# Group norm's last step moved behind the residuals, the q and k projections moved later on TensorE, and the value projection put behind the last pair's products

## The chip, the cores and the metric

One core of a Trainium2 chip runs the whole program. The metric is the device time of one execution in microseconds (us), the median over the runs. Lower is better.

## What is computed

The input is a batch of 32 images of 16 x 16 positions with 96 channels, in fp32. The reference, cut to what matters:

```
# 1: window attention on the group norm of x (8 x 8 windows, 12 heads of 8)
qkv = windows(_gn(x)) @ w_qkv + b_qkv
attn = softmax(q @ k^T * SCALE);  x = x + (attn @ v) @ w_proj + b_proj
# 2: attention without softmax over a channel-channel product, on the layer norm
fk, fv = feature_map(k), feature_map(v)
A = (fk^T @ fv) * gauss;  attn = A - lambda_full * A
t = x + (q @ attn) @ proj_w + proj_b
# 3: four experts with a top-2 gate, on the layer norm
masked = top2(softmax(ln(t) @ gate_w + gate_b))
h = gelu(ln(t) @ w1[e] + b1[e]);  y[e] = h @ w2[e] + b2[e]
out = t + sum_e masked[e] * y[e]
```

The function `_gn` is a group norm with 32 groups of 3 channels over all positions of an image.

## The kernel before

The program has two stages. The first, some 350 us long, does parts 1 and 2 and the gate for 16 blocks of two images (`NB = 16`, a block is 512 positions, or four pairs of windows). The second, from about 391 us on, does the experts in 16 tiles of 512 positions. The change touches only the first.

The first stage is a software pipeline that is written by hand. The function `schedule` calls `iteration` once for each b from 0 to 16, for each engine, and every engine has its own `iteration` that lists its steps in a fixed order. Engines are in order: a step that waits holds everything behind it on its engine. Inside iteration b, five blocks are under way at once:

- `norm`, block b + 2 (b = 0 to 13): transposing the input (`x_transpose`, L650), the statistics of the group norm on VectorE (L1191 to L1212), its last step `gn_apply` (L1220, two instructions, writes `xh`), and the projections to q and k on TensorE (`q_proj` L663, `k_proj` L667). Each projection writes the same PSUM bank (`qk_ps`). ScalarE takes a bf16 first part of it (`first_part`, L1017), VectorE subtracts that (`rest_of`, L1228), and only then may the next projection write the bank: `k_proj` waits for `q_rest`.
- `project`, block b + 1 (b = 0 to 14): `second_part` (L1021) and `third_part` (L1234) of q and k, a way through DRAM that packs them by head, and the value projection `v_proj` (L677, in two halves) with its copy `copy_v` (L1029).
- `attend`, block b (b = 0 to 15), for each pair p of windows: `scores_of` (L690), the row maxima on VectorE (`maxima` L1242, `max_parts` L1250 and L1252), their transpose (`max_transpose`, L699), the copy into q (`pack_max`, L1036), `shifted_scores` (L711), the exponential on ScalarE (`exp_probs`, L1044), and `pv` (L728), which multiplies with the values.
- `tail_a`, block b - 1 (b = 1 to 16): `pv` of the last pair, its normalisation, the first attention's projection `y0` (L757), `residual1` with the layer norm's statistics (L1268 to L1276), `norm1` (L1283), `h1_transpose` (L764), `copy_h1T` (L1063) and the first half of `kv` (L773).
- `tail_b`, block b - 2 (b = 2 to 16): the second half of `kv`, the features, the second attention up to `y1` (L799), `residual2` (L1310 to L1319), `norm2` (L1327), `h2_transpose` (L806), `copy_h2T` (L1083) and the gate's product (L812).

So iterations 2 to 13 have all five, iteration 14 has no `norm`, iteration 15 neither `norm` nor `project`, iteration 16 only the two tails. In iterations 0 and 1 TensorE fills the place of a missing tail step with products that nothing reads (`stand_in`, L848). ScalarE's order around the change is: exp_probs 2, first_part of q, pack_max 3, copy_h2T, first_part of k, copy_h1T, and in the next iteration the two second parts, exp_probs 3, and so on. It isn't changed. What orders the steps beside these lists are semaphores, such as these:

```
def max_transpose(k, u, p):
    pe.wait_ge(max_part2, done + 1)      # max_parts of the same pair, on VectorE
def q_proj(k, u):
    pe.wait_ge(xh_ready, nth(k, u))      # gn_apply
def k_proj(k, u):
    pe.wait_ge(q_rest, nth(k, u))        # rest_of q, on VectorE
```

Of the kernel before, what the change touches and what calls it, by code (L numbers as in the profile page):

```python
# [72 lines left out]
def build(nc, x, w0, b0, wp0, bp0, w1a, b1a, wp1, bp1, lk1, lv1, lk2, lv2, gw, gb, ew1, eb1, ew2, eb2, out):  # L73
    with ExitStack() as ctx:
# [308 lines left out]
        def after(k, u, n):  # L383

            return k + (u + n) // 2, (u + n) % 2
# [259 lines left out]
        def _(pe):  # L645
# [198 lines left out]
            def stand_in(count):  # L844


                for _ in range(count):
                    pe.matmul(ps[:, TAIL_B, :].rearrange("p (n t) -> p n t", t=TP), ident_b[:, :],  # L848
                              ident_b[:, :].unsqueeze(1).broadcast_to([128, 4, TP]), start=True, stop=True)

            def iteration(k, u, norm, project, attend, tail_a, tail_b):
                n, j, a, b = after(k, u, 2), after(k, u, 1), after(k, u, -1), after(k, u, -2)

                def when(there, step, *args):
                    if there:
                        step(*args)
                    elif attend and project and norm:
                        stand_in({kv: 4, attn_sum: 4, attn_times_proj: 2, fold: 2, y1: 5, h2_transpose: 2, gate: 3, pv: 3,
                                  oT1: 3, oT2: 3, y0: 5, h1_transpose: 2}[step])

                when(attend, scores_of, k, u, 0)
                when(project, v_proj, *j, 0)
                when(tail_a, pv, *a, 3)
                when(tail_b, kv, *b, 1)
                when(attend, scores_of, k, u, 1)
                when(project, v_proj, *j, 1)
                when(attend, max_transpose, k, u, 0)
                when(tail_a, oT1, *a, 0)
                when(norm, x_transpose, *n)
                when(tail_b, attn_sum, *b)  # L870
                when(attend, scores_of, k, u, 2)
                when(attend, shifted_scores, k, u, 0)
                when(tail_a, oT1, *a, 1)
                when(tail_b, attn_times_proj, *b)
                when(norm, gmean, *n)
                when(attend, max_transpose, k, u, 1)
                when(attend, scores_of, k, u, 3)
                when(tail_b, fold, *b)
                when(norm, gvar, *n)
                when(attend, shifted_scores, k, u, 1)  # L880
                when(tail_a, oT2, *a)
                when(tail_b, y1, *b)
                when(attend, max_transpose, k, u, 2)
                when(tail_a, y0, *a)
                when(attend, pv, k, u, 0)
                when(attend, pv, k, u, 1)
                when(attend, shifted_scores, k, u, 2)
                when(norm, q_proj, *n)
                when(attend, pv, k, u, 2)
                when(attend, max_transpose, k, u, 3)  # L890
                when(tail_b, h2_transpose, *b)
                when(norm, k_proj, *n)
                when(tail_a, h1_transpose, *a)
                when(tail_b, gate, *b)
                when(attend, shifted_scores, k, u, 3)
                when(tail_a, kv, *a, 0)

# [22 lines left out]
            pe.wait_ge(wq1T_copied, 1)  # L920
            pe.wait_ge(lam_col_copied, 1)
            schedule(pe, iteration)


# [262 lines left out]
        def _(dve):  # L1187
# [218 lines left out]
            def iteration(k, u, norm, project, attend, tail_a, tail_b):  # L1406
                n, j, a, b = after(k, u, 2), after(k, u, 1), after(k, u, -1), after(k, u, -2)

                drained = tail_a and not attend

                def when(there, step, *args):
                    if there:
                        step(*args)

                when(project, third_part, *j, 0)
                when(attend, maxima, k, u, 0)
                when(project, third_part, *j, 1)
                when(tail_b, features, *b, 0)
                when(attend, max_parts, k, u, 0)
                when(attend, maxima, k, u, 1)  # L1420
                when(tail_b, features, *b, 1)
                when(drained, gate_shift, 0)
                when(tail_a, normalise, *a, 0)
                when(attend, max_parts, k, u, 1)
                when(tail_b, mask_attn, *b)
                when(drained, gate_softmax, 0)
                when(norm, gn_stats_of, *n)
                when(attend, maxima, k, u, 2)
                when(norm, gn_spread_of, *n)
                when(attend, max_parts, k, u, 2)  # L1430
                when(not tail_a, weight_second_parts)
                when(tail_a, normalise, *a, 1)
                when(norm, gn_var_of, *n)
                when(tail_b, copy_fold, *b)
                when(drained, gate_compare, 0)
                when(attend, maxima, k, u, 3)
                when(norm, gn_apply, *n)
                when(tail_b, residual2, *b)
                when(tail_a, residual1, *a)
                when(attend, max_parts, k, u, 3)  # L1440
                when(tail_b, norm2, *b)
                when(norm, rest_of, *n, 0)
                when(tail_a, norm1, *a)
                when(drained, gate_rank, 0)
                when(norm, rest_of, *n, 1)
                when(tail_b, copy_gate, *b)
                when(drained, gate_shares, 0)
# [65 lines left out]
            rest_of(0, 1, 1)  # L1513
            pad_keys(1)
            schedule(dve, iteration)


# [115 lines left out]
```

## Time and profile before

| | |
|---|---|
| median of 3 runs | 672.3 us (671.5 to 674.24) |
| the profiled execution | 674.24 us, its span 672.5 us |
| TensorE (PE) matmuls | 611.3 us busy, 91% of the span, 6952 of them |
| weight loads (PEld) | 444.8 us, 66% |
| VectorE (DVE) | 529.2 us, 79% |
| ScalarE (ACT) | 491.1 us, 73% |
| GpSimd (POOL) | 79.5 us, 12% |
| DMA | 63.36 MB, q1 takes 40.0% of 16 engines |
| mean granted clock of TensorE | 0.96 |

The span is the time between the first and the last instruction that the profiler saw. The busy shares are means over both stages and say little about either. The first stage is best read from the timeline of one iteration, where each row gives the start, the length, the engine, the line, what is written from what, and in brackets the idle time just before the row with what ended it. A row may merge several instructions; a matmul in fp32 counts as two. The rows are kept in a section below.

### The profile page before, as it was taken

The page shows a single profiled execution, that of the slowest core. Times are in us where ns is not written, and L with a number is a line of the kernel's source. Part 1 is how long each engine was busy: PE and PEld are TensorE (multiplying, and loading weights), DVE is VectorE, ACT ScalarE, POOL GpSimd, SP SyncE. Part 2 cuts the span into 40 slices and gives each one's busy share as a digit, 9 for nine tenths or more (in the row PEclk, how much of TensorE's full clock was granted, in tenths as well). Part 3 has the DMA queues.
Part 4 walks back from the last instruction along what each step waited for, and adds up shares of the span by engine and source line. Part 5 has one row for each costly group of instructions (what it writes and reads, how often), then busy time and mean ns, then how long its engine had stood idle before and what let it go on. Part 6 is the DMA issues. An engine that isn't in the chain of part 4 may idle for free.

```text
span 672.5 us, 18288 instructions
## 1 busy us (share of the span) xinstructions
PE 611.3 (91%) x6952; PEld 444.8 (66%) x6952; DVE 529.2 (79%) x1383; ACT 491.1 (73%) x843; POOL 79.5 (12%) x132
## 2 busy tenths in 40 slices
PE   2589999999999999999989698899999999999995
PEld 1245677877777877777767575566666666666663
DVE  6566789888888888888754865888888888888885
ACT  1545777777777777777744265799999999999983
POOL 6000121112221012221011301300000000000000
PEclk9999999999999999999967667999999999999999
DMA  4745545444455434454410321334344433334430
GB/s 95 167 114 91 119 97 132 108 103 93 110 114 123 114 83 113 114 114 112 106 24 1 72 73 26 83 94 102 96 99 98 95 94 95 94 95 102 98 84 23
DMA packets 56113, 63.36 MB, mean 94 GB/s; under 512 B 35993, under 2 KB 46811, under 8 KB 54491
## 3 DMA queue, kind: packets, MB, share of 16 engines
q1 hardware_dynamic: 56026, 62.21, 40.0%
q8 instruction: 55, 0.90, 0.6%
q14 instruction: 32, 0.25, 0.1%
HBM read 40.02 MB, written 12.71 MB: 78 GB/s over the span
## 4 chain that ended last, share of the span: by engine, by line
PE 63%; DVE 22%; issue 7%; ACT 3%; POOL 2%; POOLq 1%; DVEq 0%; ACTq 0%
PE ps L841 8%; PE ps L842 6%; PE ps L820 6%; PE ps L818 6%; PE ps L819 6%; PE ps L773 4%; DVE neg_max L1242 3%; PE ps L833 3%; PE ps L667 3%; PE ps L848 2%; PE ps L690 2%; PE ps L711 2%; PE ps L728 2%; PE ps L812 2%; PE ps L783 2%
## 5 line engine op out<-in xcount | busy, mean ns | idle before, releaser
L1550 DVE TENSOR_TENSOR hidden_part<-hidden,hidden_part 128x512 fp32r<-128x512 f32 x192 | 129.7, 689 | 42.2 <-ACT hidden_part L1163 37.1
L1162 ACT ACTIVATE hidden<-ps,up_bias 128x512 f32<-128x512 f32 x192 | 132.5, 690 | 29.2 <-PE ps L842 28.8
L1163 ACT ACTIVATE hidden_part<-ps,up_bias 128x512 fp32r<-128x512 f32 x192 | 131.0, 683 | 0.0
L841 PE MATMUL ps<-in_a,up_a 128*128 128x512 f32 x192 | 83.9, 437 | 0.0
L818 PE MATMUL ps<-hidden_part,down_part 128*96 128x512 f32 x192 | 76.6, 399 | 0.9 <-DVE hidden_part L1550 0.8
L842 PE MATMUL ps<-in_b,up_b 128*128 128x512 f32 x192 | 76.7, 400 | 0.0
L820 PE MATMUL ps<-hidden_part,down_part 128*96 128x512 f32 x192 | 76.2, 397 | 0.0
L819 PE MATMUL ps<-hidden_part,down_part 128*96 128x512 f32 x192 | 75.6, 394 | 0.0
L1242 DVE TENSOR_REDUCE neg_max<-ps 128x12 f32<-128x768 f32 x64 | 60.6, 948 | 18.4 <-PE ps L690 16.7
L1044 ACT ACTIVATE probs<-ps 128x768 f32<-128x768 f32 x64 | 51.5, 804 | 28.5 <-PE ps L711 28.5
L1036 ACT ACTIVATE q_packed<-ps 24x768 bf16<-24x768 bf16 x64 | 51.4, 803 | 12.3 <-PE ps L699 10.6
L841 PEld LDWEIGHTS ps<-in_a,up_a 128*128 128x128 f32 x192 | 36.6, 191 | 20.7 <-issue 12.0
L728 PEld LDWEIGHTS ps<-probs,v_heads 128*32 128x32 f32 x1536 | 31.5, 112 | 16.2 <-ACT probs L1044 13.4
L728 PE MATMUL ps<-probs,v_heads 128*32 128x64 f32 x1536 | 39.4, 225 | 1.9 <-ACT probs L1044 1.8
L842 PEld LDWEIGHTS ps<-in_b,up_b 128*128 128x128 f32 x192 | 36.9, 192 | 5.6
L820 PEld LDWEIGHTS ps<-hidden_part,down_part 128*96 128x96 f32 x192 | 31.1, 162 | 13.6
L819 PEld LDWEIGHTS ps<-hidden_part,down_part 128*96 128x96 f32 x192 | 31.2, 162 | 12.9
L690 PE MATMUL ps<-k_split,q_packed 96*64 96x128 bf16 x768 | 35.3, 230 | 4.3 <-DVE neg_max L1242 3.5
L818 PEld LDWEIGHTS ps<-hidden_part,down_part 128*96 128x96 f32 x192 | 31.3, 163 | 11.7 <-DVE hidden_part L1550 3.2
L1228 DVE TENSOR_TENSOR rest_room<-ps,parts_room 96x512 f32<-96x512 f32 x32 | 21.8, 680 | 20.3 <-ACT parts_room L1017 20.3
L690 PEld LDWEIGHTS ps<-k_split,q_packed 96*64 96x64 bf16 x768 | 24.6, 114 | 18.8 <-issue 11.1
L1017 ACT ACTIVATE parts_room<-ps 96x512 bf16<-96x512 f32 x32 | 19.0, 593 | 24.6 <-PE ps L667 12.8
(170 smaller groups left out, 1178.1 us busy)
## 6 DMA issues: line engine op xcount, KB each, us to landing
mix_rows<-mix_dram SPq DMA_DIRECT2D x16, 768.0 KB, 5.4
parts_dram<-parts_room SPq DMA_DIRECT2D x32, 288.0 KB, 2.6
q_packed<-parts_dram SPq DMA_DIRECT2D x16, 288.0 KB
k_split<-parts_dram SPq DMA_DIRECT2D x32, 144.0 KB
in_c<-in_a SPq DMA_DIRECT2D x64, 64.0 KB, 4.5
x_in<-in_x SPq DMA_DIRECT2D x64, 48.0 KB, 4.2
q_packed<-parts_dram SPq DMA_DIRECT2D x16, 192.0 KB
k_split<-parts_dram SPq DMA_DIRECT2D x32, 96.0 KB
```

The source lines that it names most:

```text
L690: last = pe.matmul(s_ps[w2 * T:(w2 + 1) * T, hp // 3, 2 * (hp % 3):2 * (hp % 3) + 2, :], q_packed[u][0:KROWS, hp, w * T:(w + 1) * T], k_sp ...
L728: last = pe.matmul(o_ps[g * VW:(g + 1) * VW, r * NIT + at:r * NIT + at + T], v_heads[u][:, w, hp, :], probs[p % 2][:, hp, w2 * T:(w2 + 1) ...
L818: pe.matmul(out, w_parts[0], x_parts[0], start=start, stop=False)
L819: pe.matmul(out, w_parts[1], x_parts[0], start=False, stop=False)
L820: return pe.matmul(out, w_parts[0], x_parts[1], start=False, stop=stop)
L841: pe.matmul(up_bank(u, n), up_a[:, e, cols], in_a[u][:, :], start=False, stop=False)
L842: pe.matmul(up_bank(u, n), up_b[:, e, cols], in_b[u][:, :], start=False, stop=True).then_inc(up_ready, 1)
L1044: act.activation(probs[p % 2][:, :, :].rearrange("p (b h) t -> p b (h t)", b=2), pT_ps, ACT.Exp, scale=SCALE).then_inc(probs_ready, 1)
L1162: act.activation(hidden[n % 4][:, :], up_bank(u, n), ACT.Gelu, bias=bias).then_inc(hidden_ready, 1)
L1163: act.activation(hidden_parts[n % 4][0][:, :], up_bank(u, n), ACT.Gelu, bias=bias)\
L1242: dve.tensor_reduce(neg_max[:, :].rearrange("p (b h) -> p b h", b=2), s_ps, AX.X, ALU.max, negate=True)\
L1550: dve.tensor_tensor(hidden_parts[n % 4][1][:, :], hidden[n % 4][:, :], hidden_parts[n % 4][0][:, :].bitcast(F32), ALU.subtract).then_inc(h ...
```

## The change

Three steps are put at other places of two lists; no instruction is added, removed or altered, and no semaphore changes. ScalarE, GpSimd and the DMA queue keep their order.

```diff
@@ TensorE's iteration @@
                 when(attend, scores_of, k, u, 0)
+                when(tail_a, pv, *a, 3)
                 when(project, v_proj, *j, 0)
-                when(tail_a, pv, *a, 3)
                 when(tail_b, kv, *b, 1)
...
                 when(attend, shifted_scores, k, u, 2)
-                when(norm, q_proj, *n)
                 when(attend, pv, k, u, 2)
                 when(attend, max_transpose, k, u, 3)
+                when(norm, q_proj, *n)
                 when(tail_b, h2_transpose, *b)
-                when(norm, k_proj, *n)
                 when(tail_a, h1_transpose, *a)
                 when(tail_b, gate, *b)
+                when(norm, k_proj, *n)
                 when(attend, shifted_scores, k, u, 3)
@@ VectorE's iteration @@
                 when(attend, maxima, k, u, 3)
-                when(norm, gn_apply, *n)
                 when(tail_b, residual2, *b)
                 when(tail_a, residual1, *a)
+                when(norm, gn_apply, *n)
                 when(attend, max_parts, k, u, 3)
                 when(tail_b, norm2, *b)
                 when(norm, rest_of, *n, 0)
                 when(tail_a, norm1, *a)
```

On TensorE, behind the third `shifted_scores` (L711) of an iteration with both tails, the instructions stand as follows, with what the first of each step waits for. L728 is `pv`, L699 `max_transpose` 3, L663 `q_proj`, L806 `h2_transpose`, L667 `k_proj`, L764 `h1_transpose`, L812 the gate:

```order
 L711 MATMUL ps<-q_packed,k_split 64x64 x23
+L728 MATMUL ps<-probs,v_heads 32x64 [waits o_copied,v_copied,probs_ready]
+L728 MATMUL ps<-probs,v_heads 32x64 x11
+L699 MATMUL ps<-ident_b,neg_max_parts 24x128 [waits probs_ready,max_part2]
 L663 MATMUL ps<-xh,wqk 96x512 [waits xh_ready]
-L728 MATMUL ps<-probs,v_heads 32x64 [waits o_copied,v_copied,probs_ready]
-L728 MATMUL ps<-probs,v_heads 32x64 x11
-L699 MATMUL ps<-ident_b,neg_max_parts 24x128 [waits probs_ready,max_part2]
 L806 MATMUL ps<-ident,h 96x128 [waits h2_ready]
 L806 MATMUL ps<-ident,h 96x128 x3
-L667 MATMUL ps<-xh,wqk 96x512 [waits q_rest]
 L764 MATMUL ps<-ident,h 96x128 [waits h1_ready]
```

The q projection now stands behind a transpose that waits for `max_part2`, and the k projection, which stood ahead of `h1_transpose`, stands behind it and the gate.

On VectorE, behind `maxima` 3 (L1242) of such an iteration, L1220 is `gn_apply`, L1310 to L1319 `residual2`, L1268 to L1276 `residual1`, and L1250 and L1252 `max_parts` 3:

```order
 L1242 TENSOR_REDUCE neg_max<-ps 128x12
-L1220 TENSOR_SCALAR xh<-xT,gn_mean,gn_rstd 96x256 x2
 L1310 TENSOR_TENSOR t_all<-ps,t_0 128x384
 L1314 BN_STATS ln_stats<-t_all 128x6 x4
...
 L1271 BN_STATS ln_stats<-t_1 128x6 x4
 L1276 BN_AGGR ln_mv<-ln_stats 128x2 x4
+L1220 TENSOR_SCALAR xh<-xT,gn_mean,gn_rstd 96x256 x2
 L1250 CAST neg_max_parts<-neg_max 128x12
 L1252 TENSOR_TENSOR neg_max_parts<-neg_max,neg_max_parts 128x12
```

The group norm's last step moved past both residuals and now stands right ahead of `max_parts` 3.

On TensorE, behind the first `scores_of` (L690) of an iteration, the value projection (L677) and the last pair's `pv` (L728) change places:

```order
 L690 MATMUL ps<-k_split,q_packed 64x128 x11
+L728 MATMUL ps<-probs,v_heads 32x64 [waits v_copied,probs_ready]
+L728 MATMUL ps<-probs,v_heads 32x64 x11
 L677 MATMUL ps<-wqkv,xh 64x48 [waits k_rest]
 L677 MATMUL ps<-wqkv,xh 64x48 x7
-L728 MATMUL ps<-probs,v_heads 32x64 [waits v_copied,probs_ready]
-L728 MATMUL ps<-probs,v_heads 32x64 x11
 L773 MATMUL ps<-wqkv,h1T 128x192 [waits gate_copied,h1T_copied]
```

The products that wait for the exponential of pair 3 now stand ahead of the projection that does not.

## Rows read from the trace of the kernel before

**Rows 1.** The page, part 2: the granted clock in 40 slices of the span.

```profile
PEclk9999999999999999999967667999999999999999
```

**Rows 2.** Timeline of VectorE from 212.9 us, in iteration 8.

```profile
212.91 0.72 DVE L1220 TENSOR_SCALAR xh<-xT,gn_mean,gn_rstd 96x256 f32<-96x256 f32 x2
...
213.55 0.55 DVE L1310 TENSOR_TENSOR t_all<-ps,t 128x384 f32<-128x384 f32 x1
...
215.34 0.53 DVE L1268 TENSOR_TENSOR t<-ps,x_res 128x384 f32<-128x384 f32 x1
...
217.04 0.14 DVE L1250 CAST neg_max_parts<-neg_max 128x12 bf16<-128x12 f32 x1
...
217.35 1.04 DVE L1327 TENSOR_SCALAR h<-t_all,ln_mv,ln_rstd 128x96 f32<-128x96 f32 x4
...
218.30 0.68 DVE L1228 TENSOR_TENSOR rest_room<-ps,parts_room 96x512 f32<-96x512 f32 x1
...
218.91 1.03 DVE L1283 TENSOR_SCALAR h<-t,ln_mv,ln_rstd 128x96 f32<-128x96 f32 x4
```

**Rows 3.** Timeline of TensorE in the same stretch, one row for each step that the sum uses.

```profile
212.33 1.03 PE L799 MATMUL ps<-fold_w,h1T 97*128 97x96 f32 x8
...
215.53 0.57 PE L711 MATMUL ps<-q_packed,k_split 120*64 120x64 bf16 x24
...
216.03 1.10 PE L663 MATMUL ps<-xh,wqk 97*96 97x512 f32 x2
...
217.06 0.63 PE L728 MATMUL ps<-probs,v_heads 128*32 128x64 f32 x22
...
218.44 0.64 PE L806 MATMUL ps<-ident,h 128*96 128x128 f32 x4 [0.73 <-DVE h L1327]
...
220.00 0.64 PE L764 MATMUL ps<-ident,h 128*96 128x128 f32 x4
...
220.47 0.95 PE L812 MATMUL ps<-gate_w,h2T 97*128 97x4 f32 x8
```

**Rows 4.** Timeline of ScalarE at the end of the same iteration.

```profile
220.17 0.59 ACT L1017 ACTIVATE parts_room<-ps 96x512 bf16<-96x512 f32 x1 [0.46 <-PE ps L667]
...
220.67 0.59 ACT L1063 ACTIVATE h1T<-ps 96x512 f32<-96x512 f32 x1
```

**Rows 5.** Timeline from the end of one iteration into the next, ScalarE and TensorE.

```profile
200.45 0.59 ACT L1063 ACTIVATE h1T<-ps 96x512 f32<-96x512 f32 x1
...
201.63 0.92 PE L773 MATMUL ps<-wqkv,h1T 97*128 97x192 f32 x4
201.98 0.79 ACT L1044 ACTIVATE probs<-ps 128x768 f32<-128x768 f32 x1
...
202.47 0.53 PE L690 MATMUL ps<-k_split,q_packed 96*64 96x128 bf16 x12
...
202.83 0.62 PE L677 MATMUL ps<-wqkv,xh 97*64 97x48 f32 x16
...
203.38 0.65 PE L728 MATMUL ps<-probs,v_heads 128*32 128x64 f32 x24
...
204.15 0.66 ACT L1029 ACTIVATE v_heads<-ps 64x192 f32<-64x192 f32 x2 [0.38 <-PE ps L728]
```

**Rows 6.** Timeline of TensorE, end of iteration 14, which has no projections.

```profile
338.13 0.54 PE L728 MATMUL ps<-probs,v_heads 128*32 128x64 f32 x18 [0.91 <-ACT probs L1044]
...
339.42 0.64 PE L806 MATMUL ps<-ident,h 128*96 128x128 f32 x4 [0.64 <-DVE h L1327]
340.64 0.65 PE L764 MATMUL ps<-ident,h 128*96 128x128 f32 x4 [0.59 <-DVE h L1283]
```

**Rows 7.** Timeline of TensorE, iteration 15: its first scores and first two `pv`.

```profile
343.95 0.85 PE L690 MATMUL ps<-k_split,q_packed 96*64 96x128 bf16 x12
...
361.60 1.82 PE L728 MATMUL ps<-probs,v_heads 128*32 128x64 f32 x48
```

**Rows 8.** Windows: stretch, its length, busy time (count) of PE, PEld, DVE, ACT, POOL, then PEclk, DMA share, GB/s.

```profile
342.00:343.00 1.00, 1.00 (x27) 0.95 (x27) 0.17 (x1) 0.38 (x1) 0.00 (x0) 0.84 0.00 0
```

## The prediction

> **What bounds the kernel now.** The page's busy shares came first, then the clock by slices, the chain of waits over two iterations, and the timeline of one iteration. The stage of experts has none of the moved steps, so only the 350 us ahead of it count. There the period of an iteration is 20.22 us: the copy L1063 starts at 200.45 and again at 220.67 [rows 4, 5]. The chain of waits runs over TensorE at an iteration's start, over VectorE without a gap from about 208 to 219 us, and over TensorE again until the next iteration's first scores. The reader is to see in the timeline how tight its last part is. VectorE goes from gn_apply (212.91) through both residuals, max_parts 3 (217.04), norm2 (217.35), rest_of q (218.30) and norm1 (218.91) [rows 2]; TensorE waits for norm2 and then goes on with h2_transpose, k_proj, h1_transpose and the gate [rows 3]; ScalarE's copy of h1T starts 0.50 us behind its first part of k [rows 4]; kv and, 0.84 later, the next scores follow [rows 5]. An edit in this part goes straight into the period.
>
> **The change, step by step.** I write the new times of the iteration that begins at 202.47, where an engine takes a step 0.04 to 0.05 us after its releaser ends.
>
> *gn_apply behind the residuals.* residual2 waits for y1, which ended at 213.36 [rows 3], so it starts at 213.40, 0.15 earlier than now and not the 0.64 that gn_apply took. With the present spacings (1.79 and 1.70) residual1 starts at 215.19 and is over at 216.89. gn_apply comes there and max_parts 3 starts at 217.53 for 217.04 now. norm2 starts 0.31 later, 217.84, and ends at 218.88.
>
> *q_proj behind pv 2 and max_transpose 3.* On TensorE the room that q_proj filled (216.03) becomes idle, since pv 2 still waits for its exponential until 217.06. max_transpose waits for max_parts 3 until 217.97, q_proj starts at 218.15 and ends at 219.25, 2.1 us later than now. ScalarE's first part of q (0.59, the length of that of k in [rows 4]) ends at 219.88. rest_of q starts at 219.92 for 218.30 now, and what is queued behind it is norm1, 0.61 later: 220.53 to 221.56, for 218.91 now. h1_transpose waits for it and starts at 221.61 for 220.00 now. Between the end of h2_transpose (219.85) and that, TensorE has nothing: 1.76 us.
>
> *k_proj behind the gate.* The gate starts at 222.09 (0.47 to 0.48 behind h1_transpose, [rows 3]); it takes 0.88 before the next step, so k_proj (1.10, as long as q_proj) runs 222.97 to 224.07. Now it runs from 219.03 while VectorE makes norm1. The first part of k starts at 224.11; copy_h1T is queued behind it on ScalarE and starts at 224.61, ends at 225.20. kv starts at 225.25 and the next scores at 226.09. Now they start at 202.47 + 20.22 = 222.69. **So 3.40 us a period.** pack_max 3 and copy_h2T are held by the first part of q too, but end by 221.2, before the gate needs them. The packing of q and k through DRAM starts some 4 us later, with about 10 us in hand, so I cost it at nothing.
>
> *v_proj behind pv 3.* exp_probs 3 starts 1.53 behind copy_h1T [rows 5], at 226.14, and ends at 226.93; pv 3 starts at 226.98 for 223.60 now. v_proj, which ran ahead of it for 0.55, now comes between it and kv, so kv's second half is 3.38 + 0.55 = 3.93 us later, and with it the features and VectorE's long stretch. The copies of v wait for this pv already (L1029, [rows 5]), so nothing is won back. **The period grows by 3.9**, to 24.1 us. Bounds: 3.3 (the swap hidden) to 4.5.
>
> *How often.* Iterations 1 to 13 have norm and tail_a: 13 x 3.9 = 51 us. Iteration 0 has no norm1 to hold up; q_proj and the stand-ins ahead of k_proj cost 1.5 us (bounds 0 and 3.9). Iteration 14 has no q_proj; its swap costs nothing, since its exponential comes early. At an unchanged clock the span would be 672.5 + 51 + 1.5 = 725.
>
> *The clock.* This is the larger term. The granted clock is full until some 342 us and then drops [rows 1]. The second in which it falls is 342 to 343 [rows 8], that is, at the end of iteration 14, the first without the two projections. Ahead of the fall TensorE had been idle for 0.91, 0.64 and 0.59 us within 4 us [rows 6], 2.1 in all, with only transposes, pv and the gate's small products between. In the new tail the idle pieces are 0.96 (216.10 to 217.06), 0.3, and 1.76: 3.0 us within 5.5, and behind the last of them stand h1_transpose and the gate, the same as in iteration 14. q_proj lies between, k_proj comes only behind. The present tail has 0.8 and 0.7 us idle and both projections, and holds the clock. So the new tail looks more like the one that lost the full clock (2.4 GHz, then 1.2) than like the present one, and I take it that iterations 2 to 13 lose it at their end, 12 times. Iterations 0 and 1 have stand-ins in the tail and keep it.
>
> *Its price.* In iteration 15, at 1.2 GHz, the time from the first scores to the end of pv 0 and 1 was 343.95 to 363.42, 19.5 us [rows 7]; in the full one 202.47 to 215.60 (pT 2 starts at 215.53, [rows 3, 5]), 13.1 us. Iteration 15 lacks v_proj twice (0.62 each, [rows 5]), the input's transpose and the two means' products, 2.4 us at full clock, or 4.1 with the ratio 0.85 to 0.53 of the scores [rows 5, 7] rounded up to 1.7. So 19.5 + 4.1 - 13.1 = 10.5 us, which I round down to 10.4 since pv 2 then waits a little less. The clock came back there at 363 us, with the dense y0 and pv; I expect it back at the same place each time. Bounds: 6.3 (the missing work hides) and 13 (k_proj and the tail slow too). 12 x 10.4 = 125 us.
>
> Sum: 672.5 + 51 + 1.5 + 125 = 850 us of span. The profiled execution lay 1.7 us over its span and 0.3% above the median, so the median should be **850 us**. Own range of this case: 12 x 6.3 to 12 x 13, with 3.3 to 4.5 on the period, 795 to 890; taking not both at their ends, 810 to 885.
>
> One rule speaks against this term. The Trainium skill ("TensorE: Matmul & The Clock Gate", HAM oscillation) ties the half clock in real kernels to single long waits of TensorE, longer than any that I work out here; by it alone the sum would be 727. Its section on a second failure mode says that frequent micro-idles between groups of matmuls also make the clock oscillate; by that rule the trace agrees, since no gap ahead of 342 us was over 0.91 us.
>
> **The rivals.**
> 1. *The clock holds.* q_proj between the gaps may be enough. For it: the present tail holds it with gaps of up to 0.8 us. Against: 1.76 us is twice any gap ahead of the fall at 342. Time: 725 + 2 = 727, range 718 to 737. Chance 0.12. This is where the Trainium skill's rule on single long waits would put it.
> 2. *The clock falls in some iterations.* The trace has one such tail only, so it can't tell whether each one does it; some may just keep enough work. Half of the 12 would give 727 + 62 = 789; range 738 to 810. Chance 0.2.
> 3. *Not slower.* The copies of v on ScalarE sat idle 0.38 us for pv 3 [rows 5]; with pv 3 ahead they come that much sooner, and residual2 0.15 sooner, 0.5 x 14 = 7 us less: 665. That decides if the first part of q is there before norm2 ends. By the rows it comes at 219.88 against 218.88, and it cannot come sooner, as max_parts 3 ahead of it is on the same VectorE. Chance 0.04, half of it for a gain, half for nothing.
> 4. *The period grows by less.* If k_proj and copy_h1T overlap more than I see, 1 to 2 us a period at full clock: 686 to 700. Chance 0.04.
>
> **How the numbers follow.** The forecast, a fall in nearly every iteration from 2 to 13, has 0.6. The range of 740 to 885 holds it and most of rival 2 and leaves out rivals 1, 3 and 4, 0.2 together. A measurement of this kernel tells 0.5% (3.4 us) from no change. Slower by more than that are all cases but rival 3: 0.96. Faster 0.02, the same 0.02.
>
> **What would show it.** In the profile after: the starts of L1063 lie some 34 us apart from iteration 3 on and 24 where the clock is full; h1_transpose waits for norm1 about 1.8 us, and VectorE's L1228 for L1017 where it now doesn't; k_proj starts 3.9 us later, behind the gate; the granted clock reads 0.5 for 20 us at a time from iteration 2's end on, with its return near y0. Stage two keeps its 280 us. It is wrong if the clock stays full until iteration 14, if a period is under 23 us at full clock, or if h1_transpose isn't held by rest_of q.

## The result and the profile after

The changed kernel takes 795.9 us (median of 12 runs, 782.3 to 801.9), where the kernel before took 676.1 us in the same comparison (667.8 to 682.4). The ratio is 1.171, with a 95% interval of 1.163 to 1.179. The ratios in this document compare, for each kernel, the runs that lie near its fastest; the kernel before scatters more than most, so a ratio and the quotient of two medians can differ by one to two per cent. The forecast was 850 us with a range of 740 to 885.

The page of the profiled execution (794.84 us), with the span, TensorE's busy time, the granted clock by slices, and the two groups that carry the wait for the projections:

```profile
span 793.1 us, 18288 instructions
PE 696.5 (88%) x6952; PEld 509.3 (64%) x6952; DVE 531.1 (67%) x1383; ACT 493.5 (62%) x843; POOL 80.7 (10%) x132
PEclk9999978668668677668678667589999999999998
L1017 ACT ACTIVATE parts_room<-ps 96x512 bf16<-96x512 f32 x32 | 19.0, 594 | 101.1 <-PE ps L667 60.1
L1228 DVE TENSOR_TENSOR rest_room<-ps,parts_room 96x512 f32<-96x512 f32 x32 | 21.9, 685 | 82.9 <-ACT parts_room L1017 82.9
```

VectorE and ScalarE are as busy as before in microseconds (531.1 for 529.2, 493.5 for 491.1). TensorE is busy for 85 us more with the same 6952 products, so they ran slower. The clock, which before fell only behind 340 us [rows 1], now dips from about 100 us to the end of the first stage, and VectorE waits 82.9 us for the first parts of the projections, where the page of the kernel before has 20.3:

```profile
L1228 DVE TENSOR_TENSOR rest_room<-ps,parts_room 96x512 f32<-96x512 f32 x32 | 21.8, 680 | 20.3 <-ACT parts_room L1017 20.3
```

One tail, that of iteration 6, in the timeline of the changed kernel:

```profile
219.56 0.70 DVE L1220 TENSOR_SCALAR xh<-xT,gn_mean,gn_rstd 96x256 f32<-96x256 f32 x2
...
220.60 0.23 PE L699 MATMUL ps<-ident_b,neg_max_parts 128*24 128x128 bf16 x1 [0.28 <-DVE neg_max_parts L1252]
...
220.76 1.10 PE L663 MATMUL ps<-xh,wqk 97*96 97x512 f32 x2
...
221.69 0.60 PE L806 MATMUL ps<-ident,h 128*96 128x128 f32 x4
221.89 0.59 ACT L1017 ACTIVATE parts_room<-ps 96x512 bf16<-96x512 f32 x1 [2.28 <-PE ps L663]
...
222.52 0.69 DVE L1228 TENSOR_TENSOR rest_room<-ps,parts_room 96x512 f32<-96x512 f32 x1 [1.01 <-ACT parts_room L1017]
223.13 1.04 DVE L1283 TENSOR_SCALAR h<-t,ln_mv,ln_rstd 128x96 f32<-128x96 f32 x4
...
224.22 1.01 PE L764 MATMUL ps<-ident,h 128*96 128x128 f32 x4 [1.92 <-DVE h L1283]
...
225.02 1.71 PE L812 MATMUL ps<-gate_w,h2T 97*128 97x4 f32 x8
...
226.59 2.00 PE L667 MATMUL ps<-xh,wqk 97*96 97x512 f32 x2
...
229.12 0.58 ACT L1063 ACTIVATE h1T<-ps 96x512 f32<-96x512 f32 x1
...
229.75 1.65 PE L773 MATMUL ps<-wqkv,h1T 97*128 97x192 f32 x4 [0.39 <-ACT h1T L1063]
...
231.33 0.85 PE L690 MATMUL ps<-k_split,q_packed 96*64 96x128 bf16 x12
```

The reader is to see two things. Up to norm1 (L1283) every engine step has the length it had, and only the order makes them late: the q projection behind max_transpose, the first part of q, rest_of q, then norm1, and TensorE idle for 1.92 us ahead of L764. From L764 on the same instructions take nearly twice as long: 1.01 for 0.64, 1.71 for 0.95, 2.00 for 1.10, 1.65 for 0.92. The two stretches of a microsecond around it, and the two in which the clock came back, ahead and behind:

```profile
210.00:211.00 1.00, 1.00 (x19) 0.83 (x19) 0.29 (x2) 0.50 (x2) 0.00 (x0) 0.65 0.77 197
...
223.00:224.00 1.00, 0.00 (x0) 0.00 (x0) 1.00 (x5) 0.91 (x2) 0.01 (x1) 1.00 0.00 0
224.00:225.00 1.00, 0.78 (x4) 0.76 (x5) 0.16 (x1) 0.00 (x0) 0.63 (x1) 0.67 0.00 0
241.00:242.00 1.00, 1.00 (x35) 0.96 (x32) 0.90 (x5) 0.13 (x1) 0.00 (x0) 0.79 0.63 190
```

The clock fell within 224 to 225 us and came back within 241 to 242, about 17 us later; the time before it had come back within 210 to 211. The trace's record of the clock has such a fall in every iteration from 1 to 13. From 2 on they lasted 13.7 to 20.5 us, most of them 13.7 or 17.1; the one at 81 us, behind iteration 1, lasted 3.4. One of them, at 309.7 us, came during q_proj (1.78 us long there), ahead of the hole of its tail.

The starts of L1063, one an iteration, give the account. Times in us:

| | before | after | longer |
|---|---|---|---|
| iterations 0 and 1 (L1063 at) | 77.97 | 85.37 | 7.4 |
| iterations 2 to 13 (L1063 at) | 322.13 | 437.21 | 107.7 (9.0 each) |
| iteration 14 | 19.2 | 23.5 | 4.3 |
| the rest of the span | 331.2 | 332.4 | 1.2 |
| span | 672.5 | 793.1 | 120.6 |

A period of the iterations 2 to 13 is 20.35 us before and 29.3 after, on the mean. The rest of the span, in which the stage of experts lies, is as long as it was to 1.2 us.

### The profile page after: what moved, and what is told of

It reads as the page before. It is cut to its first block, busy times and chain, and to the rows that moved or that the text cites. A ratio compares the mean times of both kernels' runs of the same rounds, so it can differ in the third digit from the quotient of the medians.

```text
span 793.1 us, 18288 instructions
## 1 busy us (share of the span) xinstructions
PE 696.5 (88%) x6952; PEld 509.3 (64%) x6952; DVE 531.1 (67%) x1383; ACT 493.5 (62%) x843; POOL 80.7 (10%) x132
## 4 chain that ended last, share of the span: by engine, by line
PE 71%; DVE 14%; issue 6%; ACT 4%; POOL 2%; DMA 1%; POOLq 1%; DVEq 0%; ACTq 0%
PE ps L841 6%; PE ps L773 6%; PE ps L842 5%; PE ps L820 5%; PE ps L818 5%; PE ps L819 5%; PE ps L690 5%; PE ps L667 4%; PE ps L677 4%; PE ps L833 2%; PE ps L812 2%; PE ps L728 2%; PE ps L783 2%; PE ps L743 2%; DVE h L1283 2%
## 5 line engine op out<-in xcount | busy, mean ns | idle before, releaser
L1242 DVE TENSOR_REDUCE neg_max<-ps 128x12 f32<-128x768 f32 x64 | 60.6, 947 | 49.9 <-PE ps L690 49.6
L1228 DVE TENSOR_TENSOR rest_room<-ps,parts_room 96x512 f32<-96x512 f32 x32 | 21.9, 685 | 82.9 <-ACT parts_room L1017 82.9
L728 PE MATMUL ps<-probs,v_heads 128*32 128x64 f32 x1536 | 44.2, 241 | 15.7 <-ACT probs L1044 15.7
L773 PE MATMUL ps<-wqkv,h1T 97*128 97x192 f32 x128 | 50.7, 551 | 5.3 <-ACT h1T L1063 5.3
L711 PEld LDWEIGHTS ps<-q_packed,k_split 120*64 120x64 bf16 x1536 | 35.5, 126 | 23.0 <-issue 20.4
L728 PEld LDWEIGHTS ps<-probs,v_heads 128*32 128x32 f32 x1536 | 35.4, 122 | 22.3 <-ACT probs L1044 17.8
L690 PE MATMUL ps<-k_split,q_packed 96*64 96x128 bf16 x768 | 45.7, 276 | 2.3 <-DVE neg_max L1242 1.4
L690 PEld LDWEIGHTS ps<-k_split,q_packed 96*64 96x64 bf16 x768 | 32.6, 142 | 22.4 <-issue 19.0
L1029 ACT ACTIVATE v_heads<-ps 64x192 f32<-64x192 f32 x64 | 20.8, 325 | 36.4 <-PE ps L677 36.0
L711 PE MATMUL ps<-q_packed,k_split 120*64 120x64 bf16 x1536 | 41.8, 211 | 0.2
```

The lines of the kernel that those rows point to most:

```text
L690: last = pe.matmul(s_ps[w2 * T:(w2 + 1) * T, hp // 3, 2 * (hp % 3):2 * (hp % 3) + 2, :], q_packed[u][0:KROWS, hp, w * T:(w + 1) * T], k_sp ...
L711: last = pe.matmul(pT_ps[odd * T:(odd + 1) * T, hp // 3, at:at + T], k_split[u][:, odd, hp, w, :], q_packed[u][:, hp, w * T:(w + 1) * T], ...
L728: last = pe.matmul(o_ps[g * VW:(g + 1) * VW, r * NIT + at:r * NIT + at + T], v_heads[u][:, w, hp, :], probs[p % 2][:, hp, w2 * T:(w2 + 1) ...
L773: last = pe.matmul(kv_ps[im][:, p, :], h1T[u][:, at:at + TP], wqkv1[:, C:3 * C], start=True, stop=True)
```

## The experiments

Each ran beside the kernel before on one chip. Where I speak of a period, it is the distance between two starts of the copy L1063 (whose line number moves where code is added).

### The change with its hole filled

```diff
+            def fill(count):
+                for _ in range(count):
+                    pe.matmul(ps[:, TAIL_A, :].rearrange("p (n t) -> p n t", t=TP), ident_b[:, :],
+                              ident_b[:, :].unsqueeze(1).broadcast_to([128, 4, TP]), start=True, stop=True)
...
                 when(tail_b, h2_transpose, *b)
+                if norm and tail_b:
+                    fill(8)
                 when(tail_a, h1_transpose, *a)
```

> The whole change, and behind h2_transpose eight products of 512 columns that nothing reads (1.7 us at full clock, into the bank that y0 left), in the 12 iterations with both tails and norm. Theory (the idle 1.8 us is what takes the full clock away): the granted clock stays full until iteration 14, the period is 24.1 us, and the time 725 to 730 us. Rival (the clock falls from the tail's small products, or it isn't the cause of the time): the clock still falls each iteration, and the time stays at 790 to 800 us or more.

Measured: 721.4 us median (716.5 to 729.8), ratio 1.081 [1.067, 1.094]. That is 74 us less than the changed kernel, with 96 products more. In the timeline, the tail of an iteration:

```profile
201.11 0.60 PE L806 MATMUL ps<-ident,h 128*96 128x128 f32 x4
...
201.55 1.89 PE L854 MATMUL ps<-ident_b 128*128 128x512 bf16 x8
...
203.64 0.65 PE L764 MATMUL ps<-ident,h 128*96 128x128 f32 x4 [0.20 <-DVE h L1291]
204.12 0.95 PE L812 MATMUL ps<-gate_w,h2T 97*128 97x4 f32 x8
204.93 1.08 PE L667 MATMUL ps<-xh,wqk 97*96 97x512 f32 x2
...
208.03 0.53 PE L690 MATMUL ps<-k_split,q_packed 96*64 96x128 bf16 x12
208.91 0.65 PE L728 MATMUL ps<-probs,v_heads 128*32 128x64 f32 x24 [0.36 <-ACT probs L1052]
...
210.09 0.92 PE L773 MATMUL ps<-wqkv,h1T 97*128 97x192 f32 x4
```

The filler (L854) takes the place of the idle time and h1_transpose starts no sooner, yet everything behind runs at full speed. The period is 24.05 or 24.06 us in 8 of 12 cases, between 24.0 and 24.5 in all but one; that one (29.0) has a fall at 256 us. A second fall, at 276 us, lasted 3.4 us, in a period of 24.05. Without the long one the mean is 24.15 us for 20.35 before, so the order alone costs 3.8 us a period, and the clock the rest. The rival is out: the time follows the clock, and products in the hole keep it. That is not to say that this one long hole is what takes the clock: the experiment with norm1 ahead, below, has no such hole and loses it all the same, and in the changed kernel the fall at 309.7 us came ahead of the hole.

With four products in place of eight (`fill(4)`, half of the hole idle):

> The kernel of e3_fill with four products in place of eight, so half of the hole stays idle (0.9 us). Theory (what counts is how little TensorE does in the tail as a whole): falls in some iterations only, 722 to 750 us. Rival (one gap must be over 1 us to take the clock): it holds as with eight, 718 to 728 us.

Measured: 738.3 us (728.3 to 753.4), ratio 1.097 [1.081, 1.112]. The profiled execution has two falls in iterations 2 to 13, at 106 and 328 us, and their periods are 28.1 and 28.6 for 24.0 to 24.7 in the others. Half filled, the tail loses the clock now and then. That is rival 2 of the prediction, in this kernel and not in the changed one. How often it does so in the other executions was not traced. Their mean granted clocks run from 0.906 to 0.952 and their times over 25 us, so it varies.

### One part of the change at a time

gn_apply behind the residuals, nothing else (VectorE's part of the diff):

> The kernel before with gn_apply behind the residuals alone; both projections keep their places. Theory (the chain through gn_apply, worked out from the trace as in the prediction): q_proj waits on TensorE until 217.6 for 216.0 and holds pv 2 and max_transpose behind it, the next scores come 1.1 us later, and since both projections still lie in the tail the clock holds: 12 x 1.1 = 13 us more, ratio 1.02. Rival (any hole of 1.5 us takes the clock): the clock falls each iteration and the ratio is 1.08 or more.

Measured: 692.7 us (684.0 to 698.6), ratio 1.029 [1.021, 1.038]. q_proj waits 1.56 us for gn_apply, holds pv 2 behind it, and the period is 21.34 us in most cases, 1.0 to 1.1 longer. In four periods of the profiled execution the clock fell, for 3.4 us only (22.5 to 22.8 us each). A hole of 1.56 us with both projections close behind did not take the clock for long there. The theory holds for that execution, which is the fastest of the four: two others took 698.6 us at a mean granted clock of 0.938 for its 0.967. Executions of the kernel before differ as much (0.944 to 0.981), and no trace shows where these two lost it.

q_proj behind pv 2 and max_transpose 3, nothing else:

```diff
-                when(norm, q_proj, *n)
                 when(attend, pv, k, u, 2)
                 when(attend, max_transpose, k, u, 3)
+                when(norm, q_proj, *n)
```

> The kernel before with q_proj behind pv 2 and max_transpose 3 alone. Theory: q_proj 1.6 us later, rest_of q and norm1 1.1 us later, the next scores 1.1 to 1.2 us later, clock held by both projections: 15 us more, ratio 1.02. Rival (q_proj out of the hole ahead of pv 2 is what takes the clock): ratio 1.08 or more.

Measured: 693.8 us (692.4 to 705.7), ratio 1.043 [1.036, 1.050], between the 1.02 that was expected and the rival's 1.08. At a full clock the period is 21.3 us, 1.0 to 1.1 longer as worked out; in three periods of the profiled execution (705.7 us, the slowest of the five) the clock fell and they took 25.4 to 26.5 us. That it would hold was wrong for those.

k_proj behind h1_transpose and the gate, nothing else:

```diff
-                when(norm, k_proj, *n)
                 when(tail_a, h1_transpose, *a)
                 when(tail_b, gate, *b)
+                when(norm, k_proj, *n)
```

> The kernel before with k_proj behind h1_transpose and the gate alone. Theory: copy_h1T is held by the first part of k, the next scores come 1.75 us later, 23 us more at a full clock. TensorE then has idle pieces of 0.9, 0.75 and 0.9 us in the tail with transposes and the gate behind, near to iteration 14's: if the clock holds the ratio is 1.035, if it falls (what the theory that k_proj kept the clock says) 1.10 or more with 0.5 in every iteration.

Measured: 743.8 us (734.3 to 748.3), ratio 1.112 [1.100, 1.124]. The timeline of one tail:

```profile
199.71 0.65 PE L728 MATMUL ps<-probs,v_heads 128*32 128x64 f32 x24
...
201.34 0.64 PE L806 MATMUL ps<-ident,h 128*96 128x128 f32 x4 [0.73 <-DVE h L1327]
...
202.89 0.64 PE L764 MATMUL ps<-ident,h 128*96 128x128 f32 x4 [0.91 <-DVE h L1283]
203.37 0.97 PE L812 MATMUL ps<-gate_w,h2T 97*128 97x4 f32 x8
204.20 2.00 PE L667 MATMUL ps<-xh,wqk 97*96 97x512 f32 x2
```

The idle pieces are 0.73 and 0.91 us, about those of iteration 14 before [rows 6], and the clock falls at the gate's end: k_proj takes 2.00 us. It falls in nine of the iterations 2 to 13; eight of the periods take 26.1 to 27.4 us, the other four 22.6 to 24.1. Without a fall a period is then some 2.4 us longer than before, where 1.75 was expected. Over 12 periods that is 29 of the 69 us, and most of the other 40 is clock. Of the three parts this one costs most.

The whole change but with k_proj in its old place:

> The whole change with k_proj back ahead of h1_transpose. Theory (k_proj alone fills most of the 1.8 us hole and ends the queue on ScalarE sooner): the next scores come 1.8 us later than in the kernel before, 22.1 to 22.4 us a period, the clock holds in most iterations, 700 to 715 us. Rival (the hole ahead of norm1 takes the clock whatever fills its end): the clock falls in every iteration, 760 us or more.

Measured: 714.5 us (712.8 to 729.7), ratio 1.068 [1.060, 1.076], 81 us less than the whole change. The period is 21.95 us at a full clock and the clock falls in three iterations of the profiled execution (27.0 to 27.3 us each). k_proj needs rest_of q and not norm1, so it can run in the hole; its wait is 0.96 us and h1_transpose follows it without one:

```profile
189.69 1.04 DVE L1283 TENSOR_SCALAR h<-t,ln_mv,ln_rstd 128x96 f32<-128x96 f32 x4
189.82 1.10 PE L667 MATMUL ps<-xh,wqk 97*96 97x512 f32 x2 [0.96 <-DVE rest_room L1228]
190.78 0.64 PE L764 MATMUL ps<-ident,h 128*96 128x128 f32 x4
```

The two sets of single parts do not add up: gn_apply, q_proj and k_proj alone cost 3%, 4% and 11%, together with the swap 17%, and the first two with the swap 7%. At a full clock the periods are some 1.0, 1.1 and 2.4 us longer with one part each, 1.7 with the first two and the swap, and 3.8 with all.

### The swap of pv 3 and the value projection

Undone in the changed kernel:

```diff
                 when(attend, scores_of, k, u, 0)
-                when(tail_a, pv, *a, 3)
                 when(project, v_proj, *j, 0)
+                when(tail_a, pv, *a, 3)
```

> The change without its third part: the value projection stands ahead of the last pair's products again. Theory (the three parts add up): the second half of kv comes 0.55 us sooner at full clock and about 1 us sooner at the half one, so 12 to 13 periods give 7 to 13 us: 783 to 789 us. Rival (the products of the last pair right behind the scores are what brings the full clock back early): the half clock lasts some 20 us a period as in iteration 15 of the kernel before, and the time rises to 830 to 860 us.

Measured: 789.4 us (782.7 to 797.7), ratio 1.182 [1.165, 1.199], which can't be told from the changed kernel's 1.171 [1.163, 1.179]. The periods of iterations 3 to 13 are 29.5 us on the mean for 29.7. The rival is out, since the half clock again lasted 13.7 or 17.1 us in nearly all of them. My figure for the swap was wrong too: 0.2 us a period and not 0.55 to 1. At the half clock kv and the scores take 2.4 us instead of 1.4 and the exponential between is ScalarE's and no slower, so pv 3 hardly waits for it and the swap moves nothing. At a full clock it moves kv as worked out: in the filled kernel pv 3 waits 0.36 us for its exponential, and the second half of kv starts 2.06 us behind the first scores (208.03 to 210.09), for 1.49 before. What that is worth in the period there was not measured, since no run has the filled kernel without the swap.

Done alone:

> The kernel before with the third part of the change alone. Theory: the exponential of pair 3 is ready 0.1 us before its products are due, so the swap moves the value projection by 0.6 us and kv by nothing: the time of before within 0.5%. Rival (the copies of the values are on the critical path): 13 x 0.55 = 7 us slower, or, if their wait for the last pair was the limit, up to 5 us faster.

Measured: 683.9 us (678.2 to 684.4), ratio 1.025 [1.014, 1.036]. The profiled execution took 678.2 us; its iterations are 0.15 to 0.2 us longer up to iteration 14 (2.8 us in all) and its drained part 1.2 us more. So the swap alone isn't free, as the theory had it, and by the medians (683.9 for 675.6) the rival's 7 us would be there. The trace accounts for 4 us only, and the granted clock for the rest: three of the four executions had a mean clock of 0.944 and took 683.8 to 684.4 us, where the kernel before took 682.2 and 682.4 us at 0.943. It also had executions at up to 0.981, down to 663.8 us. At like clocks the swap costs 2 to 4 us. Whether it also makes the low clock more frequent, four executions can't tell.

### norm1 ahead of rest_of q

```diff
-                when(norm, rest_of, *n, 0)
                 when(tail_a, norm1, *a)
+                when(norm, rest_of, *n, 0)
```

> The whole change, with norm1 ahead of rest_of q on VectorE in all iterations. Theory (norm1 queued behind the late rest_of q makes the gap): h1_transpose follows h2_transpose at once, the period falls to about 22.3 us at full clock (k_proj behind the gate still costs 2.2 us), the clock holds, and the time is 695 to 710 us. Rival (the late k_proj makes most of it, the gap little): the time falls by under 25 us, to 770 us or more.

Measured: 762.3 us (760.1 to 763.4), ratio 1.144 [1.136, 1.152]: 34 us less than the whole change, neither the theory's 695 to 710 nor quite the rival's under 25. The timeline of a tail at full clock shows why:

```profile
372.01 1.10 PE L663 MATMUL ps<-xh,wqk 97*96 97x512 f32 x2
372.94 0.60 PE L806 MATMUL ps<-ident,h 128*96 128x128 f32 x4
373.14 0.59 ACT L1017 ACTIVATE parts_room<-ps 96x512 bf16<-96x512 f32 x1 [2.59 <-PE ps L663]
373.76 0.80 ACT L1036 ACTIVATE q_packed<-ps 24x768 bf16<-24x768 bf16 x1
373.77 0.64 PE L764 MATMUL ps<-ident,h 128*96 128x128 f32 x4 [0.22 <-DVE h L1283]
374.59 0.59 ACT L1083 ACTIVATE h2T<-ps 96x512 f32<-96x512 f32 x1
375.23 1.05 PE L812 MATMUL ps<-gate_w,h2T 97*128 97x4 f32 x8 [0.82 <-ACT h2T L1083]
376.15 1.08 PE L667 MATMUL ps<-xh,wqk 97*96 97x512 f32 x2
```

The wait for norm1 is gone but for 0.22 us. Now the gate waits 0.82 for copy_h2T, which ScalarE takes only behind the first part of q and pack_max 3. I had left out that second queue: with norm1 late it was covered (in the changed kernel the gate doesn't wait for it), and without that cover it is what comes last. From q_proj's start to k_proj's it is 4.1 us for 4.7 in the filled kernel. The theory's full clock didn't come either: it fell in 11 of the iterations 2 to 13, and ten of the periods are 27.0 to 28.1 us. In such a tail the idle pieces are 0.91, 0.29, 0.23 and 0.82 us, and k_proj takes 2.00 us behind the last (in iteration 11, at 347.82). So the one hole of 1.9 us is not needed for the fall. What this tail shares with the changed kernel and with k_proj moved alone is k_proj behind the gate.

### Holding the clock where the projections are missing

The kernel before, with four products at each of the two places in iterations 14 and 15 (bank FRONT, behind a wait for the last copy of v):

```diff
                 when(norm, q_proj, *n)
+                if attend and not norm:
+                    pe.wait_ge(v_copied, 2 * NB)
+                    fill(4)
...
                 when(norm, k_proj, *n)
+                if attend and not norm:
+                    fill(4)
```

> The kernel before, with four products of 512 columns that nothing reads at each place where q_proj and k_proj are missing, in iterations 14 and 15 (bank of the projections). Theory (the missing projections let the clock fall at 342 us): the clock stays full through iteration 15, which shortens from 25.6 to some 19.5 us: ratio 0.99. Rival (the clock falls there for the missing x_transpose and means or the idle pieces themselves): the fall stays at 342 us, ratio 1.00.

Measured: 666.4 us median (664.0 to 667.6, 10 runs), for 674.8 us before (663.6 to 682.0); ratio 0.9996 [0.9965, 1.0028]. The mechanism is as the theory has it: the granted clock stays full from 341 to 366 us and iteration 15 takes 18.7 us for 25.6. By the median that is 8 us. By the lowest times, 664.0 for 663.6 us before, it is nothing. The mean granted clock of each execution says why: the kernel before had 0.981 in its two lowest (663.6 and 663.9 us) and 0.944 to 0.960 in those above 674 us, the filled one 0.973 to 0.981 in all ten. By these means the best executions of the kernel before spend some 25 us at the half clock, as the best filled ones do, and the traced one, with 0.960, some 54. That it is the fall at 342 us which the best ones lack fits, but no trace of such an execution shows it. What the filler buys is that every execution is like those.

The same, with products in the waits of iteration 16 too (`fill(4)` ahead of attn_sum, `fill(13)` ahead of h2_transpose, `fill(2)` ahead of h1_transpose, all `if not attend`):

> The kernel of e8_hold_drain, and in iteration 16 products that nothing reads in the waits ahead of attn_sum (4), h2_transpose (13) and h1_transpose (2). Theory (iteration 16 loses the clock in its idle pieces): no fall ahead of 395 us, and 3 to 5 us less than e8_hold_drain: about 662 us. Rival (there VectorE is the bound, TensorE's clock costs nothing): the same 666 us within 1 us.

Measured: 664.2 us (662.2 to 665.9, 12 runs), for 676.2 us before (663.8 to 682.4); ratio 0.9945 [0.9917, 0.9973]. The theory came in only in part: a fall in iteration 16 is still there, at 382 us, but lasts 6.8 us where that of e8_hold_drain (the version with products in iterations 14 and 15 alone) lasts 20.5. The median is 2.2 us less than that version's, between the theory's 3 to 5 and the rival's nothing, and the intervals of the two ratios overlap a little. This is the best version here, 0.55% below the kernel before by the ratio, 1.8% by the medians, and its runs spread over 4 us where those of before spread over 19. The clock lines of the two pages, the one of e8_hold_drain first:

```profile
PEclk9999999999999999999999587999999999999998
```

```profile
PEclk9999999999999999999999979999999999999998
```

The dip behind slice 20 of before [rows 1] is first moved to iteration 16 and then cut to one slice.

### Why the half clock was shorter than in iteration 15

> The kernel before; only iteration 15 gets products that nothing reads where v_proj (3 of 512 columns each half) and x_transpose (2) are missing. It asks why the half clock lasted 14 to 17 us a period in the changed kernel and 20.5 us in iteration 15. Theory (v_proj and x_transpose, which iteration 15 lacks, bring the clock back early): after the fall at about 342 us the half clock lasts 14 to 17 us, and the time is about that of before, within 0.5%. Rival (it is the place of the fall in the tail): it lasts 20.5 us again, and iteration 15 gets 1 to 3 us longer.

Measured: 673.5 us (668.4 to 677.3), ratio 1.011 [1.006, 1.016]; its profiled execution has the clock fall at 341 us, in the same tail as before, and these two stretches:

```profile
350.00:351.00 1.00, 1.00 (x6) 0.56 (x6) 0.00 (x0) 0.00 (x0) 0.00 (x0) 0.56 0.00 0
351.00:352.00 1.00, 1.00 (x15) 0.49 (x15) 0.51 (x1) 0.88 (x2) 0.00 (x0) 1.00 0.00 0
```

It was back at about 351 us, 10 us after the fall, before y1 and y0: not the rival's 20.5 us, and less than the theory's 14 to 17. TensorE's rows say which of the added products (L854) had run by then:

```profile
346.94 1.46 PE L854 MATMUL ps<-ident_b 128*128 128x512 bf16 x3
...
351.38 0.82 PE L854 MATMUL ps<-ident_b 128*128 128x512 bf16 x3
...
352.67 0.60 PE L854 MATMUL ps<-ident_b 128*128 128x512 bf16 x2
```

Only the first three stand ahead of the return. So products in the place of the first half of v_proj go with an early return, and those in the places of its second half and of x_transpose came too late to have a part in it. That v_proj's own products, of 48 columns, do the same fits the changed kernel, which has them and was back after 14 to 17 us, but it isn't shown. The fall itself also came earlier in the tail here (1.8 us ahead of the start of L1063, for 1.4 us behind it in the kernel before), which leaves some room to the rival. Iteration 15 took 23.8 us for 25.6, with 8 products more. The times against before give no gain (ratio 1.011, the medians 673.5 for 676.2 us), and a later stretch of this execution ran at the half clock for 34 us.

## Why the prediction was right or wrong

The direction and the mechanism (late steps in the order, and falls of the clock on top) were right, and one term, the price of a fall, was put at nearly twice what it is. That the result lies in the range of 740 to 885 us is in part luck: the range was drawn wide to take in most of rival 2, and the narrower one worked out for the forecast case alone, 810 to 885 us, misses 796.

*The order term* was 51 + 1.5 us, from 3.9 a period. The filled kernel measures 24.15 us at a full clock for 20.35 before, 3.8 a period. The links are in the timeline: h1_transpose waits 1.92 us for norm1 (1.76 worked out), k_proj is behind the gate, copy_h1T behind the first part of k. Iterations 0 and 1 cost 7.4 instead of 5.4 us. In the kernel with four products in the hole, which is the same up to there, no fall stands behind iteration 1 and they cost 4.8 (L1063 at 82.77), so some 2.6 us of the 7.4 go with that short fall. The order makes 12 x 3.8 + 4.8 = 50 us, for 52.5.

*That the clock falls* in the tail of each of the iterations 2 to 13 was right, though the one at 309.7 us came before the hole that was to bring it on; it fell behind iteration 1 too, for 3.4 us, which I had excluded for its stand-ins. Rival 1, by which it would hold, is out. Rival 2, by which it falls in half of them, gives 789 us and so comes near the measured time, but for the wrong reason: there was no iteration from 2 to 13 without a fall, and each fall cost about half of what both cases assume.

*Its price* is where the prediction failed. I put it at 10.4 us a time from iteration 15, with bounds of 6.3 and 13. The 12 falls, from the end of iteration 2 to the end of 13, cost 107.7 - 12 x 3.8 = 62 us in the iterations 2 to 13 and 4.3 in iteration 14. That is 5.5 us a fall, below the lower bound, and 66 us for 125 (69 with the short one). The step behind it was "I expect it back at the same place each time". It came back 14 to 17 us after the fall, ahead of y1, y0 and the first two pv, which ran at full speed. The piece at the half clock was then the tail and the first half of the iteration, not all of it. In the timeline after, the time from the first scores to the end of pv 0 and 1 is 16.9 us (231.33 to 248.25), for 13.7 in the filled kernel: 3.2 us, where 10.4 was worked out. From h1_transpose to the next scores it is 7.1 us for 4.4. These 2.7 us of the tail I had only in the upper bound. I had counted v_proj and x_transpose as work that iteration 15 lacks, so as time to be added. By the run with products in iteration 15 (e9_iter15_work), products in the place of v_proj's first half also go with an early end of the half clock. The lower bound assumed that they cost nothing, not that they shorten it.

*The swap* moves the second half of kv by 0.57 us at a full clock, as worked out (0.55). Undone in the changed kernel it gives 0.2 us a period, mostly at the half clock, which I hadn't asked. *The cover of copy_h2T* was named (it ends before the gate needs it) without the price if norm1 no longer covers it: 0.82 us, seen in e4_norm1_first.

*Rival 3*, not slower: its point was whether the first part of q is there before norm2 ends. In the timeline after it ends at 222.48 and norm2 at 221.50. *Rival 4*, a period less than 23 us at full clock: the filled kernel excludes it.

Single long waits do not sort these runs. In e7_k_only (k_proj moved alone) and in e4_norm1_first (norm1 ahead of rest_of q) the longest idle piece of the tail is 0.91 us and the clock falls, in the changed kernel it is 1.92, and in the trace of e5_gn_only (gn_apply moved alone) a piece of 1.56 us with two projections behind costs next to nothing. So the traces decide against the Trainium skill's rule on single long waits ("TensorE: Matmul & The Clock Gate", HAM oscillation) as a forecast for this kernel. What the Trainium skill ("TensorE: Matmul & The Clock Gate", the section on a second failure mode) says of frequent micro-idles between groups of matmuls, that they too make the clock oscillate, fits these runs better. What in such a tail decides between a fall and none stays open: without products in the tail, k_proj behind the gate goes with falls in 9 to 12 of 12 iterations in the traces, and k_proj ahead of it with 0 to 4; with k_proj behind it, four or eight products in the hole leave two, one of them of 3.4 us with the eight.

## What to carry to other kernels

In a software pipeline with in-order engines, price a moved step by what is queued behind it on every engine: here a projection 2 us late held a norm on VectorE, and the second projection held a copy on ScalarE. A long product in a sparse stretch of TensorE's work may be what holds its clock: with k_proj alone put back the changed kernel took 81 us less. Before moving such a product, look in the trace for a place where the same stretch stands without it, as in a pipeline's drain. For the price of a fall look at how the clock comes back too, and use a loop iteration with the same work, not a drained one; where a hole can't be closed, products that nothing reads can go into it: here they held up no step and gave back 74 of 120 us.

## What the runs showed of the hardware

At 1.2 GHz TensorE can be busy all the time and stay there: in iteration 15 of the kernel before it was busy for 19.00 of 19.47 us, and the clock came back only at the end of it. Here the busy time of a stretch didn't say whether the clock would rise or fall in it. Also, half of a filler is not half of its effect: with four products the clock held in ten of twelve iterations of one execution, and the times scattered over 25 us.
